# Two residual blocks with group norms on one core: a pair's statistics on another engine, new instruction orders, and unused matmuls in the prologue

### Which function is being tuned?

```python
def reference(x, W1, b1, g1, beta1, W2, b2, g2, beta2, W3, b3):      # x: 16 x 192 x 56 x 56, float32
    x = x + hadamard(gn(x))            # gn: 32 groups of 6 channels, per image; the first 192 rows and
                                       # columns of the 256 Hadamard matrix / 16, over the channels
    h = to_nhwc(gn(x))
    h = gelu(layernorm(h @ W1.T + b1, g1, beta1), approximate=False)   # over the 192 channels, eps 1e-6
    h = gelu(layernorm(h @ W2.T + b2, g2, beta2), approximate=False)
    h = h @ W3.T + b3
    return x + to_nchw(h)

def gn(v, G=32, eps=1e-5):
    g = v.reshape(B, G, C // G, H, W)
    m, s = mean(g, axis=(2, 3, 4)), var(g, axis=(2, 3, 4))
    return ((g - m) / sqrt(s + eps)).reshape(v.shape)
```

### What does the change do?

The group norm moments of the second pair's blocks 0 and 1 are summed by eight ScalarE activations with an accumulator (`moments`), not by VectorE's bn_stats. `idle(n)` issues n matmuls whose result nobody reads, at six places of TensorE's prologue. Each engine gets three orders of the step, `first` for steps 0 to 5, `step` for 6 to 41 and `last` from 42 on, and the third pair's bn_stats are spread differently over steps 0 to 3. In `last` the calls that have nothing to do there are left out, and the rest keeps its order but for x1_split_lo and split_x1, which stand earlier; on ScalarE `first` interleaves the same calls as before in another order.

```diff
-FIRST_STATS = {0: (36, 36), 1: (36, 46), 2: (46, 46), 3: (46, 54)}
+FIRST_STATS = {0: (36, 43), 1: (43, 47), 2: (47, 50), 3: (50, 54)}
...
+        acc = sb("acc", [128, 2, 2, 2], F32)
...
+            def idle(n):
+                for _ in range(n):
+                    nc.tensor.matmul(tm[1][:, 1, 0:512], ones[:, 0:TT], ones[:, 0:512], start=True, stop=True,
+                                     skip_group_check=True)
+            def first(g):
+                group(g, 0, 0)
+                h_ab(h_unit(g, 0))
+                transposes(g - 2, 1, 1)
+                group(g, 0, 1)
+                h_c(h_unit(g, 0))
+                h_left(h_unit(g, 0))
+                gn_means(gn2_pair(g), 1)
+                gn_means(gn1_pair(g), 0)
+                group(g - 1, 1, 0)
+                transposes(g, 0, 0)
+                l3_ab(g - 2)
+                group(g - 1, 1, 1)
+                transposes(g, 0, 1)
+                w1_shift(gn2_pair(g))
+                h_shift(h_shift_pair(g))
+                l3_c(g - 2)
+                h_ab(h_unit(g, 1))
+                transposes(g - 1, 1, 0)
+                h_c(h_unit(g, 1))
+                h_left(h_unit(g, 1))
             def step(g):
                 group(g, 0, 0)
                 transposes(g - 2, 1, 1)
...
                 w1_shift(gn2_pair(g))
                 h_shift(h_shift_pair(g))
                 l3_c(g - 2)
-                h_ab(h_unit(g, 1))
-                h_c(h_unit(g, 1))
                 transposes(g - 1, 1, 0)
-                h_left(h_unit(g, 1))
...
             pe.wait_ge(s_cload, 32)
             pe.wait_ge(s_fill, 1)
+            pe.wait_ge(s_ones, 1)
+            pe.wait_ge(s_bn[0], U - 1)
+            idle(9)
             gn_means(0, 0)
             pe.wait_ge(s_h16, 1)
+            idle(12)
             h_shift(0)
+            idle(8)
             for a in range(U):
                 h_ab(a)
                 h_c(a)
             h_left(U - 1)
+            idle(16)
             gn_means(0, 1)
+            idle(12)
             pe.wait_ge(s_wcen, 1)
             w1_shift(0)
             pe.wait_ge(s_wlo, 3)
-            pe.wait_ge(s_ones, 1)
-            run(step)
+            idle(14)
+            run(first, step, last)
...
 # ScalarE: the step(g) of steps 6 to 41 in its new order
             def step(g):
+                squares(g, 0, 0, 0)
+                squares(g, 0, 0, 1)
+                gelu(g - 2, 1, 1)
+                gelu_hi(g - 2, 1, 1)
+                scaled_hi(xs_unit(g, 0), 0)
+                squares(g, 0, 1, 0)
+                squares(g, 0, 1, 1)
+                scaled_hi(xs_unit(g, 0), 1)
+                split_left(g)
+                scaled_hi(xs_unit(g, 0), 2)
+                squares(g - 1, 1, 0, 0)
+                split_x1(unit_at(g + 1), 0)
+                squares(g - 1, 1, 0, 1)
+                split_x1(unit_at(g + 1), 1)
+                gelu(g, 0, 0)
+                split_x1(unit_at(g + 1), 2)
+                gelu_hi(g, 0, 0)
+                squares(g - 1, 1, 1, 0)
+                squares(g - 1, 1, 1, 1)
+                gelu(g, 0, 1)
+                gelu_hi(g, 0, 1)
+                gelu(g - 1, 1, 0)
+                gelu_hi(g - 1, 1, 0)
...
+            def moments(b, part):
+                unused = ge_hi + ge_lo
+                if b == 0 and part == 0:
+                    for u in range(U):
+                        act.wait_ge(s_load[u], 96)
+                for k in range(2):
+                    at = SLOT + b * BLK + k * (HW // 2)
+                    done = 4 * b + 2 * part + k
+                    if done >= 4:
+                        act.wait_ge(s_acc, done - 3)
+                    nc.scalar.activation(unused[done % 4][:, :, :, :].rearrange("p a b t -> p (a b t)")[:, 0:HW // 2],
+                                         X[:, at:at + HW // 2], (ACT.Copy, ACT.Square)[part],
+                                         scale=float(HW) ** (-1, -0.5)[part],
+                                         accum_out=acc[:, part, b, k:k + 1]).then_inc(s_acc, 1)
             act.wait_ge(s_small, 32)
             act.wait_ge(s_cload, 32)
...
                 weights_hi(n)
             nc.scalar.activation(w3st, w3st, ACT.Copy, scale=W_SCALE).then_inc(s_wcen, 1)
             weights_hi(2)
+            moments(0, 0)
+            moments(0, 1)
+            moments(1, 0)
             for b in range(3):
                 split_x1(0, b)
-            run(step)
+            moments(1, 1)
+            run(first, step, last)
...
 # VectorE
                 for a, b in (divmod(i, 3) for i in blocks):
-                    if a >= N:
+                    if a >= N or a // U == 1 and b < 2:
                         continue
-                    if b == 0:
+                    if b == 0 or a // U == 1:
                         dve.wait_ge(s_load[a % U], 48 * (a // U + 1))
                     ins = nc.vector.bn_stats(bn[0][:, (a // U) % 2, b, a % U, :], xcols(a, b))
                     if a % U == U - 1:
...
                     if b == 2:
                         ins.then_inc(s_bn[0], 1)
-            def stats_part(g, i):
+            def stats_part(g, i, parts=3):
                 first, end = FIRST_STATS.get(g, (3 * (g + STATS_AHEAD), 3 * (g + STATS_AHEAD + 1)))
-                stats_x(range(first + (end - first) * i // 3, first + (end - first) * (i + 1) // 3))
-
-            def first_stats(g):
-                if g == 0:
-                    stats_x(range(25, 36))
+                stats_x(range(first + (end - first) * i // parts, first + (end - first) * (i + 1) // parts))
...
+                moments = q == 1 and n == 0
+                if not moments:
+                    for b in range(2):
+                        nc.vector.bn_aggr(gst[n][:, :, b], bn[n][:, q % 2, b, :, :].rearrange("p u s -> p (u s)"))
                 for i in range(2):
                     last = nc.vector.bn_aggr(gst[n][lower[i], :, 2 + i],
                                              bn[n][lower[i], q % 2, 2, :, :].rearrange("p u s -> p (u s)"))
...
                     do(nc.vector.tensor_tensor(gst[n][:, 0, :], gst[n][:, 0, :], b3, ALU.subtract))
                 do(nc.vector.tensor_tensor(gsq_ch[:, :], gst[n][:, 0, :], gst[n][:, 0, :], ALU.mult))
-                nc.vector.tensor_tensor(gst[n][:, 1, :], gst[n][:, 1, :], gsq_ch[:, :], ALU.add).then_inc(s_gst, 1)
+                squares = nc.vector.tensor_tensor(gst[n][:, 1, :], gst[n][:, 1, :], gsq_ch[:, :], ALU.add)
+                if moments:
+                    link(squares)
+                    dve.wait_ge(s_acc, 8)
+                    nc.vector.tensor_tensor(gst[0][:, :, 0:2], acc[:, :, :, 0], acc[:, :, :, 1], ALU.add).then_inc(s_gst, 1)
+                else:
+                    squares.then_inc(s_gst, 1)
...
+            def first(g):
+                stats_part(g, 0, 6)
+                stats_part(g, 1, 6)
+                stats_part(g, 2, 6)
+                stats_part(g, 3, 6)
+                gn_stats(gn2_pair(g), 1)
+                stats_part(g, 4, 6)
+                stats_part(g, 5, 6)
+                gn_stats(gn1_pair(g), 0)
+                residual(h_unit(g, 0), 0)
+                residual_left(h_unit(g, 0))
+                residual(h_unit(g, 0), 1)
+                normalise(g, 0, 0)
+                split_left_lo(g)
+                gn_var(gn2_pair(g), 1)
+                stats_x1(h_unit(g, 0), 0)
+                stats_x1(h_unit(g, 0), 1)
+                residual(h_unit(g, 0), 2)
+                normalise(g, 0, 1)
+                gn_shift(gn2_pair(g), 1)
+                scaled_lo(xs_unit(g, 0), 0)
+                scaled_lo(xs_unit(g, 0), 1)
+                gn_var(gn1_pair(g), 0)
+                x1_split_lo(unit_at(g + 1), 0)
+                x1_split_lo(unit_at(g + 1), 1)
+                scaled_lo(xs_unit(g, 0), 2)
+                final_ab(g - 2)
+                stats_x1(h_unit(g, 0), 2)
+                normalise(g - 1, 1, 0)
+                gn_w1_bias(gn2_pair(g))
+                x1_split_lo(unit_at(g + 1), 2)
+                gn_shift(gn1_pair(g), 0)
+                scaled_lo(xs_unit(g, 1), 0)
+                gn_h_bias(h_shift_pair(g))
+                final_c(g - 2)
+                scaled_lo(xs_unit(g, 1), 1)
+                scaled_lo(xs_unit(g, 1), 2)
+                residual(h_unit(g, 1), 0)
+                residual(h_unit(g, 1), 1)
+                normalise(g - 1, 1, 1)
+                residual(h_unit(g, 1), 2)
+                stats_x1(h_unit(g, 1), 0)
+                stats_x1(h_unit(g, 1), 1)
+                residual_left(h_unit(g, 1))
+                stats_x1(h_unit(g, 1), 2)
             def step(g):
                 stats_part(g, 0)
-                first_stats(g)
                 stats_part(g, 1)
                 stats_part(g, 2)
                 gn_stats(gn2_pair(g), 1)
                 gn_stats(gn1_pair(g), 0)
                 residual(h_unit(g, 0), 0)
+                residual(h_unit(g, 0), 1)
                 normalise(g, 0, 0)
```

(140 more changed lines are left out.)

### What did one profiled run look like?

One profiled execution on the slowest core, in us unless ns is written; L12 is line 12 of the kernel. 1 busy time (PEld: TensorE's weight loads), 2 busy tenths in 40 slices (PEclk: granted clock), 3 DMA queues, 4 the chain that ended last, 5 costly groups with the idle time before them and its releaser, 6 DMA issues.

```text
span 951.6 us, 22193 instructions
## 1 busy us (share of the span) xinstructions
PE 839.3 (88%) x8345; PEld 556.7 (58%) x8345; DVE 799.7 (84%) x1413; ACT 811.4 (85%) x2390; POOL 579.4 (61%) x420
## 2 busy tenths in 40 slices
PE   0637779899999999999999999999999999988975
PEld 0215546566666666666666666666666666666652
DVE  7799799999999999999999999999897878554522
ACT  0735777789998998899989999899899998999972
POOL 0543455457666676676766766667567675767671
PEclk9976798999999999999999999999999999999997
DMA  9643022223323333233332423323112131212122
GB/s 292 194 116 92 1 68 67 73 68 101 104 68 105 101 105 101 72 102 104 101 105 67 128 78 96 103 74 105 34 40 68 34 95 40 72 35 68 34 67 67
DMA packets 52090, 81.99 MB, mean 86 GB/s; under 512 B 14608, under 2 KB 14736, under 8 KB 51856
## 3 DMA queue, kind: packets, MB, share of 16 engines
q1 hardware_dynamic: 51984, 80.58, 28.0%
HBM read 41.23 MB, written 39.32 MB: 85 GB/s over the span
## 4 chain that ended last, share of the span: by engine, by line
DVE 39%; ACT 31%; PE 15%; POOL 7%; issue 5%; SPq 1%; DMA 1%; POOLq 0%; ACTq 0%
ACT z L659 10%; DVE z L1052 7%; ACT ge L671 7%; ACT ge_hi L689 5%; DVE X L901 5%; DVE xs_lo L892 5%; POOL ge_lo L783 5%; DVE bn L918 4%; DVE bn L874 4%; DVE x_lo L1034 4%; ACT x_hi L636 3%; ACT ge L676 3%; PE tm L551 3%; ACT xs_hi L625 2%; DVE X L1067 2%
## 5 line engine op out<-in xcount | busy, mean ns | idle before, releaser
L783 POOL TENSOR_TENSOR ge_lo<-ge,ge_hi 128x512 f16<-128x512 f32 x196 | 321.4, 1650 | 105.7 <-ACT ge_hi L689 105.7
L775 POOL TENSOR_TENSOR rs<-ssq,neg_half 128x4 f32<-128x4 f32 x196 | 224.5, 1145 | 190.4 <-ACT z L659 190.0
L659 ACT ACTIVATE z<-tm 128x194 f32<-128x194 f32 x784 | 250.5, 338 | 57.6 <-PE tm L551 55.8
L1052 DVE TENSOR_TENSOR z<-tm,rs 128x768 f32<-128x768 f32 x196 | 186.0, 949 | 46.5 <-POOL rs L775 44.6
L689 ACT ACTIVATE ge_hi<-ge 128x512 f16<-128x512 f32 x196 | 166.5, 849 | 4.5
L659 ACT ACTIVATION_READ_ACCUMULATOR z<-tm 128x1 f32 x784 | 167.5, 214 | 0.0
L671 ACT ACTIVATE ge<-tp,par 128x512 f32<-128x512 f32 x196 | 154.7, 789 | 11.7 <-PE tp L563 11.4
L901 DVE SCALAR_TENSOR_TENSOR X<-hl,h_bias,X 128x512 f32<-128x512 f32 x138 | 101.9, 741 | 42.3 <-PE hl L407 42.1
L563 PE MATMUL tp<-cst,z 128*128 128x128 f32 x784 | 122.6, 280 | 7.6 <-ACT ge L671 5.9
L636 ACT ACTIVATE x_hi<-X,gscale 128x512 f16<-128x512 f32 x144 | 105.2, 732 | 21.9 <-DVE gshift L990 21.9
L1034 DVE SCALAR_TENSOR_TENSOR x_lo<-X,gscale,x_hi 128x512 f16<-128x512 f32 x144 | 103.6, 744 | 5.1 <-ACT x_hi L636 5.0
(11 more groups left out here) (170 smaller groups left out, 1875.4 us busy)
## 6 DMA issues: line engine op xcount, KB each, us to landing
out<-X SPq DMA_DIRECT2D x48, 512.0 KB, 2.9
X<-x SPq DMA_DIRECT2D x40, 512.0 KB, 4.0
out<-X SPq DMA_DIRECT2D x98, 128.0 KB, 3.0
X<-x SPq DMA_DIRECT2D x80, 128.0 KB, 4.0
X<-x SPq DMA_DIRECT2D x8, 576.0 KB, 4.6
X<-x SPq DMA_DIRECT2D x16, 144.0 KB, 4.7
X<-weights SPq DMA_DIRECT2D x1, 1024.0 KB, 10.6
out<-X SPq DMA_DIRECT2D x8, 64.0 KB, 2.9
```

Source lines behind the costliest of these rows:

```text
L659: last = nc.scalar.activation(z[n][:, 2 * h + k, i * TW:(i + 1) * TW], tm[h][:, i, k * TW:(k + 1) * TW], ACT.Square, scale=float(C) ** -0. ...
L775: nc.gpsimd.tensor_tensor(rs[n][:, 2 * h:2 * h + 2, :], ssq[n][:, 2 * h:2 * h + 2, :], neg_half[0:TT, 0:4].rearrange("p (i k) -> p i k", i=2),
L783: nc.gpsimd.tensor_tensor(ge_lo[n][:, g % 2, PART[h], :], ge[n][:, PART[h], :], ge_hi[n][:, g % 2, PART[h], :], ALU.subtract).then_inc(s_g ...
L1052: nc.vector.tensor_tensor(z[n][:, 2 * h:2 * h + 2, 0:2 * C].rearrange("p k (i o) -> p i k o", i=2), tm[h][:, :, 0:2 * TW].rearrange("p i ( ...
```

### How long did it take before?

| | |
|---|---|
| time, median of 3 runs (lowest to highest) | 953.49 us (949.47 to 953.74) |
| profiled execution, its own time / its span | 953.4 / 951.6 us |
| mean granted TensorE clock | 0.969 |
| busy share of the span: TensorE, VectorE, ScalarE, GpSimd | 88%, 84%, 85%, 61% |
| bytes read and written in HBM | 41.23 MB, 39.32 MB |
| chain that ended last: VectorE, ScalarE, TensorE, GpSimd | 39%, 31%, 15%, 7% |

### What was expected?

It took VectorE, nearly full, to bound the kernel before 150 us and TensorE, 97.60% busy, from 200 us on. Sum: 953.5 - 5 (statistics) - 1.5 - 3 (clock) - 2.5 (first orders) = 941.5 us, range 931 to 951.

### Faster or slower?

Change in run time: -1.5%.

| | before | after |
|---|---|---|
| time, median | 952.20 us (949.47 to 953.74, 4 runs) | 938.35 us (936.49 to 938.49, 4 runs) |
| ratio, 95% interval | | 0.9849 (0.9826 to 0.9873) |
| profiled execution / span | 953.4 / 951.6 us | 938.49 / 936.7 us |
| mean granted TensorE clock | 0.969 | 0.985 |
| chain: VectorE, ScalarE, TensorE | 39%, 31%, 15% | 32%, 9%, 48% |

The account below looks back on a forecast made before the run.

Parts of the forecast that it names:

- The statistics: Before 150 us: twelve bn_stats of the second pair leave VectorE, about 7.1 us, of which 5 us were counted.
- That ScalarE hides its passes: Before 75 us: eight passes, some 14 us, nearly all hidden, as ScalarE is busy only 6.62 of 25 us.
- The clock: Unit 0 and 50 to 100 us: faster matmuls give about 1.5 us, plus 3 us counted of 8 at full clock.
- The orders of the first six steps: Steps 0 to 5: 2.5 us, an estimate, from waits that VectorE's long runs of statistics made.
- The middle steps: From 200 us, TensorE 97.60% busy: new orders remove no matmul, so zero, within 3 us either way.
- The last steps: Steps from 42 on: they keep their loop, so nothing was counted.

### Why was the prediction right, and where it missed?

The time forecast was 941.5 us, in a range of 931 to 951 us, a gain of 12 us; measured was 938.35 us against 952.20 us, a gain of 13.85 us. The cause that it named first was right, but the total owes something to luck. **The main cause is that VectorE was the critical engine while the second pair was brought level, and the change took the second pair's statistics off it**, onto a ScalarE that was idle there: putting the twelve bn_stats of 512 elements (and two of 64) back on VectorE cost 7.7 us (946.03 us). The middle steps' new orders come next: with the old ones in steps 6 to 41 the kernel took 944.36 us, 6.0 us more, of which the trace bears out 3.9 us for the middle and 1.0 us where the old orders meet the new ones of the last steps. The new orders of steps 0 to 5 are worth 4.1 us (942.41 us without them). The unused matmuls are worth nothing that the times show (937.97 us without them).

Step by step (lengths "by the trace" run from the first matmul of the second group mean, or between two places; a place ends with final_c, VectorE's last addition to that unit):

- *The statistics, 7.1 us off VectorE, of which 5 count.* The mechanism was right, the size low: 7.7 us by the times, 6.7 us by the stretch from the second group mean to the end of place 5. Nearly all of the work taken away was on the path. Discounting it was not borne out in the changed kernel. It would have been for the move alone: with only the moments moved, in the old kernel, the time fell 3.4 us (948.67 us), and the run of ten bn_stats of the third pair, 5.94 us, still stood ahead of the residual.
- *That ScalarE hides its passes.* Right. A pass took 1.49 us from start to start, its accumulator read in it, so all eight took 12 us where some 14 were forecast, and six of the eight ran between 56.43 and 65.4 us; ScalarE then waited 3.1 us for VectorE before its next work. Two stood behind split_x1 and ended at 73.5 us, with 1.9 us to spare before the first squares.
- *The clock, 1.5 + 3 us.* Wrong, and the clearest miss of a mechanism. The granted clock between 50 and 75 us did rise, from 0.71 to 0.93, but the time did not fall. The step that failed is the one that counted matmul time won on the path, with nothing for the unused matmuls' own time on it and nothing for what came later. Nine of them ran at the lower level, 0.45 us each (4.02 us), and the first group mean began 1.7 us after its data, against 0.15 us without them; twelve more took 4.02 us and moved w1_shift, the matmuls behind the second group mean, to 5.33 us behind that mean from 4.73 us. The Trainium skill ("TensorE: Matmul & The Clock Gate", "Wait — 56ns, not 53.3ns?") gives 426.7 ns from start to start for 512 columns at 1.2 GHz and 215.7 ns at 2.4 GHz. The trace agrees, with weight loads 0.43 us apart in the first nine and twelve of the matmuls in 2.75 us (0.23 us each) at the next place. Gains are there too: the first group of step 0 took 1.9 us and not 3.4 us, and the first final_c came 1.8 us sooner after the second group mean. But TensorE then waited 1.55 us for VectorE's statistics in step 0 (at 79.27 us), and in the next place the granted clock, 1.00 without the unused matmuls, fell to 0.72 (130 to 142 us), which took the 1.8 us back: 27.02 us against 25.15 us. From the second group mean to the end of place 5 it is 159.2 us with them and 159.0 us without. Whether the unused matmuls brought about that later fall is open: with them and the old middle orders the clock stayed at 1.00 there.
- *The orders of the first six steps, 2.5 us.* Right in kind, low in size: 4.1 us by the times, 3.6 us by the trace. TensorE's wait for the residual that frees a PSUM bank, the longest kind with the old orders of these steps (5.2 us in all from 75 to 250 us), is 1.8 us with the new ones.
- *The middle steps, zero within 3 us.* Wrong: 6.0 us by the times, 3.9 us by the trace (575.28 us against 579.19 us for places 5 to 39). What failed was reading 97.60 us busy of 100 as time that nothing but fewer matmuls could shorten, and the 2.4% of idle time as not to be had. Over four periods TensorE's idle time fell from 9.62 to 8.00 us, and its busy time, with the same matmuls, from 399.86 to 398.24 us, half of the gain each. Exchanging residual and normalise on VectorE alone removed the group mean's wait on a residual (3.0 us in all from 250 to 810 us) and took the period of six steps from 102.37 to 102.00 us; the whole new order brings 101.56 us. The waits of TensorE's matmuls by name, 13.6 us in all before and 14.1 us after, do not account for the gain.
- *The last steps, nothing.* Right for their period, 15.16 us before and after; not for the last two places, which gained 2.2 us. 1.3 us is the clock of the last matmuls. Some 0.8 us goes with the new order of the last steps, by traces at nearly one clock for these two places: 27.10 us (clock 0.81) in the old kernel with only the statistics moved, 26.25 and 26.27 us (0.80 and 0.81) in two kernels with the new orders. Besides the calls named in the description of the change, that order also puts normalise of layer 2 ahead of final_c on VectorE. No run put the old last steps back.

That the sum came out near the result is luck in part: three terms too low (statistics, first orders and middle, which lack 10.3 us by the times and 6.7 us by the traces) stood against one too high (4.5 us for the clock). Taken one at a time, the parts add up by the times to more than the whole: 7.7 + 6.0 + 4.1 us is 17.8 us, and the change brought 13.85 us. The traces fit better. The 14.9 us between the two spans are 10.5 us up to place 5 (6.7 + 3.6 us by the runs without one part), 3.9 us up to place 39 and 2.4 us behind it, less 1.8 us by which the second group mean came later (rounded). The medians of few runs carry 1 to 2 us of scatter each.

The other 0.44 us of the middle's 0.81 us was not tried by itself. The traces show two candidates. VectorE in the old step 9 (timeline: start, us, line):

```profile
264.63 0.15 DVE L981 COPY gscale<-gscale 64x1 f32<-64x1 f32 x1
...
265.53 0.75 DVE L1034 SCALAR_TENSOR_TENSOR x_lo<-X,gscale,x_hi 128x512 f16<-128x512 f32 x1
...
266.79 0.67 DVE L1075 SCALAR_TENSOR_TENSOR X<-hl,X 128x512 f32<-128x512 f32 x1
267.38 0.95 DVE L1052 TENSOR_TENSOR z<-tm,rs 128x768 f32<-128x768 f32 x1
```

and the weight loads of TensorE that wait for it in step 9 and at the start of step 10:

```profile
266.33 0.10 PEld L540 LDWEIGHTS tm<-bias,ones 64*128 64x128 f16 x2 [0.38 <-DVE x_lo L1034]
...
268.38 0.42 PEld L563 LDWEIGHTS tp<-cst,z 128*128 128x128 f32 x4 [0.35 <-DVE z L1052]
```

In the new order x_lo comes ahead of the group norm's scale and shift, and z ahead of final_c:

```profile
255.45 0.74 DVE L1174 SCALAR_TENSOR_TENSOR x_lo<-X,gscale,x_hi 128x512 f16<-128x512 f32 x1
256.21 0.15 DVE L1121 COPY gscale<-gscale 64x1 f32<-64x1 f32 x1
...
257.11 0.95 DVE L1192 TENSOR_TENSOR z<-tm,rs 128x768 f32<-128x768 f32 x1
257.98 0.68 DVE L1215 SCALAR_TENSOR_TENSOR X<-hl,X 128x512 f32<-128x512 f32 x1
```

Neither wait is left, and that step is 0.6 us shorter (16.55 us from one final_c to the next, 17.17 before); of the other five steps none changed by more than 0.2 us. With the exchange of residual and normalise alone this step stayed at 17.17 us, so its 0.6 us belongs to the other moved calls. What share each of them has stays open. What the new spread of the third pair's statistics is worth alone was not run either.

### What carries over to other kernels?

Find the stretch in which a different engine leads than in the rest, and move work off it onto one that the windows show idle; what follows right behind the moved work decides how much of it comes out. An engine that the profile shows 97.6% busy may still have time to give, in its idle time and in what counts as busy: look for the waits that come back every period, on its weight loads too, exchange the call that releases them with the one ahead of it, and judge by the period, not by the sum of the waits. Before filling waits with unused matmuls, price them at the lower clock level and compare each with the wait that it must fit in.

### What was not expected of the hardware?

- In the 20 to 25 us window the profile grants TensorE a clock of 1.00, while the unused matmuls of 512 columns that began at 23.05 us started 0.43 us apart, and from 28.00 us on twelve took 2.75 us. The granted clock of a window in which the engine had hardly worked (nothing before 23.05 us) did not tell the rate of its first matmuls; their own spacing did.
- The low spells of the clock do not recur at the same place: two kernels with the same code up to step 5 had a granted clock of 0.72 and of 1.00 from 130 to 142 us, and one place of the pipeline took 27.02 us in one and 25.16 us in the other.
- How late the first loads land moves the start of the whole program: the first group mean began at 23.97 us in the kernel before and at 26.68 us in the same kernel with only the second pair's statistics moved, although nothing ahead of it had been changed; the load that VectorE's statistics had waited for last let them go on at 20.03 us in one and at 22.75 us in the other. Stretches that begin behind the prologue compare better than whole times.
